# An LSTM recurrence on one core: the three groups of output slices become 1, 1 and 2 wide, the pair last

**Profile.** The page is one execution under the profiler, slowest core; times in us unless marked ns, Lnnn a source line. Parts: engine busy times, 40 slices in busy tenths (PEclk is TensorE's granted clock), DMA queues, the critical chain, the costliest instruction groups (busy, mean ns, idle before and its releaser), DMA issues.

```text
span 7610.6 us, 478139 instructions
## 1 busy us (share of the span) xinstructions
PE 5553.7 (73%) x206857; PEld 4384.7 (58%) x206857; DVE 5873.0 (77%) x43694; ACT 2756.7 (36%) x18896; POOL 62.9 (1%) x38
## 2 busy tenths in 40 slices
PE   8877777777777777777777777777777777777776
PEld 4345555555555555555565555565555555555555
DVE  6977777777777777777777777777777777777777
ACT  2123333333333333333333333333333333333333
POOL 0110000000000000000000000000000000000000
PEclk9989999999999999999999999999999999999999
DMA  2000000000000000000000000000000000000000
GB/s 83 0 28 9 6 8 9 7 9 9 9 6 8 9 7 9 9 9 6 9 9 7 9 9 9 6 9 9 7 9 9 9 6 9 9 7 9 9 9 7
DMA packets 83020, 78.19 MB, mean 10 GB/s; under 512 B 69941, under 2 KB 69961, under 8 KB 79689
## 3 DMA queue, kind: packets, MB, share of 16 engines
q1 hardware_dynamic: 80674, 45.63, 2.2%
q10 hardware_dynamic: 40, 0.01, 0.0%
HBM read 19.94 MB, written 8.39 MB: 4 GB/s over the span
## 4 chain that ended last, share of the span: by engine, by line
DVE 53%; PE 43%; issue 4%; DMA 0%; ACT 0%; DVEq 0%; SPq 0%; ACTq 0%
PE ps L702 34%; DVE work L533 22%; DVE pre L537 8%; DVE gc L546 7%; DVE uv L542 6%; PE ps L661 4%; DVE work L561 3%; DVE work L557 2%; PE ps L615 2%; DVE work L550 2%; PE ps L650 1%; DVE pair_a L465 1%; PE ps L670 0%; DMA work<-in_x_dram 0%; DVE work L489 0%
## 5 line engine op out<-in xcount | busy, mean ns | idle before, releaser
L702 PE MATMUL ps<-wh_parts,work 128*32 128x256 f16 (+1 forms) x196608 | 4029.5, 238 | 1818.3 <-DVE work L561 1817.5
L702 PEld LDWEIGHTS ps<-wh_parts,work 128*32 128x32 f16 x196608 | 3579.1, 97 | 2511.6 <-DVE work L561 2404.1
L533 DVE STREAM_TRANSPOSE work<-ps 128x128 f32<-128x128 f32 (+1 forms) x6144 | 1983.7, 348 | 1474.3 <-PE ps L702 1474.1
L374 ACT ACTIVATE gc<-pre 128x6 f32<-128x6 f32 (+1 forms) x6144 | 1253.4, 204 | 4334.8 <-DVE pre L537 4334.8
L382 ACT ACTIVATE tanh_c<-gc 128x2 f32<-128x2 f32 (+1 forms) x6144 | 1220.5, 199 | 104.2 <-DVE gc L546 26.6
L561 DVE SCALAR_TENSOR_TENSOR work<-work 128x2 f16<-128x2 f32 (+1 forms) x6144 | 979.1, 159 | 70.8
L546 DVE SCALAR_TENSOR_TENSOR gc<-uv 128x2 f32<-128x2 f32 (+1 forms) x6144 | 961.5, 156 | 70.8
L557 DVE TENSOR_TENSOR work<-gc,tanh_c 128x2 f32<-128x2 f32 (+1 forms) x6144 | 978.3, 159 | 34.0 <-PE ps L670 26.2
L378 ACT ACTIVATE gc<-pre 128x2 f32<-128x2 f32 (+1 forms) x6144 | 964.6, 188 | 0.0
L550 DVE SCALAR_TENSOR_TENSOR work<-gc,tanh_c 128x2 f16<-128x2 f32 (+1 forms) x6144 | 963.2, 157 | 0.3
L542 DVE SCALAR_TENSOR_TENSOR uv<-gc 128x4 f32<-128x4 f32 (+1 forms) x6144 | 921.9, 150 | 0.0
(11 more groups left out here) (73 smaller groups left out, 848.9 us busy)
## 6 DMA issues: line engine op xcount, KB each, us to landing
work<-xT SPq DMA_DIRECT2D x66, 256.0 KB, 3.0
work<-in_x_dram SPq DMA_DIRECT2D x8, 1024.0 KB, 6.4
out_dram<-work SPq DMA_DIRECT2D x64, 128.0 KB, 2.3
wx_sb<-in_L_cond_Wh_dram SPq DMA_DIRECT2D x1, 4096.0 KB, 16.9
wx_sb<-in_L_cond_Wx_dram SPq DMA_DIRECT2D x4, 1024.0 KB, 4.9
wh_parts<-in_L_cond_W_f_dram SPq DMA_DIRECT2D x1, 1024.0 KB, 5.6
wh_parts<-in_L_cond_W_i_dram SPq DMA_DIRECT2D x1, 1024.0 KB, 8.1
wh_parts<-in_L_cond_W_h_dram SPq DMA_DIRECT2D x1, 1024.0 KB, 10.3
```

The costliest lines, as they stand in the source:

```text
L374: act.activation(gc[:, lo:hi, 0:6], pre[:, lo:hi, 0:6], ACT.Tanh, scale=unscale_half)\
L533: ins = dve.transpose(turned_gates[:, lo * P:lo * P + cols], ps8[:, g, 0:cols])
L702: ins = pe.matmul(ps8[32 * j:32 * j + 32, g, 0:(hi - lo) * P], h_cols[:, k, t % INJECT, :], whm_of[:, k, part, j, lo:hi, :], start=False, ...
```

**Timings so far.**

| | us |
|---|---|
| median of 3 runs | 7603.44 (7600.91 to 7603.91) |
| profiled execution, its own time | 7612.79 |
| its span | 7610.6 |
| PE busy | 5553.7 (73%) |
| PE weight loads busy | 4384.7 (58%) |
| DVE busy | 5873.0 (77%) |
| ACT busy | 2756.7 (36%) |

**Reference program.**

```python
x = x + _L0_cond_ref(x, cond_1024, ...)    # gated linear recurrence over 2048 steps, (2, 2048, 512)

xW = jnp.einsum('ntd,dg->ntg', x, Wx) + b
def step(carry, xw_t):
    prev_h, prev_c = carry
    a = xw_t + prev_h @ Wh                 # (2, 512) @ (512, 2048)
    i = sigmoid(a[:, :H]); f = sigmoid(a[:, H:2*H])
    o = sigmoid(a[:, 2*H:3*H]); g = tanh(a[:, 3*H:])
    next_c = f * prev_c + i * g
    next_h = o * jnp.tanh(next_c)
    return ((next_h, next_c), next_h)
x = x + scan(step)                         # 2048 steps, batch of 2
```

**Patch.** The groups become 1, 1 and 2 slices, and the three orders are written anew. The step starts with the products of group 1's h; group 1's outputs are complete first, then group 0's, and the pair's last. `h_cols` holds two time slots of 64 columns in place of eight of 32; a step loads a window of 32 columns that puts h at the rows of that step. Step t's rows in the eight-step block are renumbered. `gc`, `pre` and `uv` are laid out gate by gate inside a group, so that operations on the pair run over contiguous elements. `FOLD` is 1 for every group, so `cols_of` and `fold_of` give the same matmul shapes as before, and the branches for a fold of 2 are not taken. The eight stores of the next round's x product (ScalarE) move from steps 56 to 62 to steps 60, 61 and 62, as 3, 3 and 2. The injection is still every eighth step.

```diff
-SLICES = ((0, 2), (2, 3), (3, 4))
+SLICES = ((0, 1), (1, 2), (2, 4))
+
+FOLD = (1, 1, 1)
...
-STORE_FIRST = GROUP - INJECT
-
-
-PE_ORDER = [(0, 0), (0, 1), (1, 1), (0, 2), (1, 0), (1, 2), (2, 2), (2, 1), (2, 0)]
-DVE_ORDER = [("tr", 0), ("tr", 1), ("sum", 0), ("sum", 1), ("tr", 2), ("mul", 0), ("sum", 2), ("cell", 0),
-             ("mul", 1), ("cell", 1), ("mul", 2), ("h", 0), ("high", 0), ("cell", 2), ("low", 0), ("high", 1),
-             ("h", 1), ("high", 2), ("low", 1), ("h", 2), ("low", 2)]
-ACT_ORDER = [("gates", 0), ("sig", 0), ("gates", 1), ("gates", 2), ("tanh", 0), ("tanh", 1), ("sig", 1),
+STORE_FIRST = GROUP - 4
+H_AT = 32
+
+
+PE_ORDER = [(2, 1), (1, 1), (0, 1), (1, 0), (2, 0), (1, 2), (0, 0), (0, 2), (2, 2)]
+DVE_ORDER = [("tr", 1), ("sum", 1), ("tr", 0), ("sum", 0), ("mul", 1), ("tr", 2), ("cell", 1), ("mul", 0),
+             ("sum", 2), ("cell", 0), ("h", 1), ("high", 1), ("mul", 2), ("low", 1), ("cell", 2), ("high", 0),
+             ("h", 0), ("low", 0), ("h", 2), ("high", 2), ("low", 2)]
+ACT_ORDER = [("gates", 1), ("gates", 0), ("sig", 1), ("tanh", 1), ("gates", 2), ("tanh", 0), ("sig", 0),
              ("sig", 2), ("tanh", 2)]
...
-        gates_rows = turned_gates.rearrange("p (n r) -> p n r", r=32)
-        h_cols = work[:, 4608:5120].bitcast(F16).rearrange("p (k t c) -> p k t c", k=NK, t=INJECT)
-        pre = sb("pre", [P, NK, GATES * BATCH], F32)
-        gc = sb("gc", [P, NK, (GATES + 1) * BATCH], F32)
-        uv = sb("uv", [P, NK, 2 * BATCH], F32)
+        h_cols = work[:, 4608:4864].bitcast(F16).rearrange("p (k t c) -> p k t c", k=NK, t=2)
+        pre_all = sb("pre_all", [P, NK * GATES * BATCH], F32)
+        gc_all = sb("gc_all", [P, NK * (GATES + 1) * BATCH], F32)
+        uv_all = sb("uv_all", [P, NK * 2 * BATCH], F32)
...
+        def group(g):
+            lo, hi = SLICES[g]
+            n, w = hi - lo, (hi - lo) * BATCH
+            return lo, hi, n, w, gc_all[:, lo * 10:hi * 10], pre_all[:, lo * 8:hi * 8], uv_all[:, lo * 4:hi * 4]
+
+        def row_of(t, g, q):
+            if FOLD[g] == 2:
+                return 8 * (t % 4) + 2 * q
+            return 8 * (t % 8 // 2) + 2 * (t % 2)
...
                         if what == "gates":
                             wait_dve(act, t, ("sum", g))
-                            act.activation(gc[:, lo:hi, 0:6], pre[:, lo:hi, 0:6], ACT.Tanh, scale=unscale_half)\
+                            act.activation(gc[:, 0:3 * w], pre[:, 0:3 * w], ACT.Tanh, scale=unscale_half)\
...
-                    row, next_row = t % INJECT, (t + 1) % INJECT
+                    now = (t + 1) % 2
                     for what, g in DVE_ORDER:
-                        lo, hi = SLICES[g]
-                        cols = GATES * NC * (hi - lo)
+                        lo, hi, n, w, gc, pre, uv = group(g)
+                        cols = n * P // FOLD[g]
+                        o = gc[:, 4 * w:5 * w].rearrange("p (k b) -> p k b", b=BATCH)
+                        high = h_cols[:, lo:hi, now, H_AT:H_AT + 2]
...
                             wait_dve(dve, t, ("tr", g))
-                            rows = gates_rows[:, lo * GATES:hi * GATES]
-                            ins = dve.tensor_tensor(
-                                pre[:, lo:hi, :].rearrange("p k (g b) -> p (k g) b", b=BATCH),
-                                rows[:, :, 4 * row:4 * row + 2], rows[:, :, 4 * row + 2:4 * row + 4], ALU.add)
+                            rows = turned_gates[:, lo * P:lo * P + cols].rearrange("p (c r) -> p c r", r=32)
+                            if FOLD[g] == 1 and n == 2:
+                                into = pre.rearrange("p (c k b) -> p k c b", k=n, b=BATCH)
+                                rows = rows.rearrange("p (k c) r -> p k c r", k=n)
+                            else:
+                                into = pre.rearrange("p (c r) -> p c r", c=GATES * n // FOLD[g])
+                            row = row_of(t, g, 0)
+                            ins = dve.tensor_tensor(into, rows[..., row:row + 2 * FOLD[g]],
+                                                    rows[..., row + 4:row + 4 + 2 * FOLD[g]], ALU.add)
...
-                for g, (lo, hi) in enumerate(SLICES):
-                    for j in range(NJ):
-                        pe.matmul(ps8[32 * j:32 * j + 32, g, 0:(hi - lo) * P], pick[:, t // INJECT, :],
-                                  xg_of[:, j, lo:hi, :], start=True, stop=False,
-                                  tile_position=(0, 32 * j), skip_group_check=True)
+                for g in range(NG):
+                    f = FOLD[g]
+                    if t % (8 // f) == 0:
+                        for q in range(f):
+                            at = 2 * (f - 1) - 2 * q
+                            for j in range(NJ):
+                                pe.matmul(ps8[32 * j:32 * j + 32, g, 0:cols_of(g)],
+                                          pick[f][:, t // (8 // f), at:at + 32], fold_of(xg_of[:, j], g, q),
+                                          start=(q == 0), stop=False, tile_position=(0, 32 * j), skip_group_check=True)
...
-                    if t % INJECT == 0:
-                        wait_dve(pe, t - 1, *(("tr", g) for g in range(NG)))
+                    if any(t % (8 // f) == 0 for f in FOLD):
+                        wait_dve(pe, t - 1, *(("tr", g) for g in range(NG) if t % (8 // FOLD[g]) == 0))
...
                         for k in range(*SLICES[kg]):
                             for part in range(2):
                                 last = at == LAST[g] and k == SLICES[kg][1] - 1 and part == 1
-                                for j in range(NJ):
-                                    ins = pe.matmul(ps8[32 * j:32 * j + 32, g, 0:(hi - lo) * P],
-                                                    h_cols[:, k, t % INJECT, :],
-                                                    whm_of[:, k, part, j, lo:hi, :],
-                                                    start=False, stop=last, tile_position=(0, 32 * j),
-                                                    skip_group_check=True)
-                                    if last and j == NJ - 1:
-                                        ins.then_inc(pe_gates[s], 1)
+                                for q in range(FOLD[g]):
+                                    window = H_AT - row_of(t, g, q)
+                                    for j in range(NJ):
+                                        ins = pe.matmul(ps8[32 * j:32 * j + 32, g, 0:cols_of(g)],
+                                                        h_cols[:, k, t % 2, window:window + 32],
+                                                        fold_of(whm_of[:, k, part, j], g, q), start=False,
+                                                        stop=last and q == FOLD[g] - 1, tile_position=(0, 32 * j),
+                                                        skip_group_check=True)
+                                        if last and q == FOLD[g] - 1 and j == NJ - 1:
+                                            ins.then_inc(pe_gates[s], 1)
...
-STORES = {STORE_FIRST + n: (n,) if n < 6 else (6, 7) for n in range(7)}
+STORES = {STORE_FIRST: (0, 1, 2), STORE_FIRST + 1: (3, 4, 5), STORE_FIRST + 2: (6, 7)}
+
+
+def cols_of(g):
+
+    return (SLICES[g][1] - SLICES[g][0]) * P // FOLD[g]
+
+
+def fold_of(strip, g, q):
+
+    lo, hi = SLICES[g]
+    if FOLD[g] == 1:
+        return strip[:, lo:hi, :]
+    if hi - lo == 2:
+        return strip[:, lo + q, :]
+    return strip[:, lo, q * (P // 2):(q + 1) * (P // 2)]
```

More of the change, by code:

```diff
@@ L35 @@
 BLOCK = 2 * HALF
-INJECT = 8
 N_VEC = NW * NK + BATCH * NK
@@ L86, in build @@
         identf = sb("identf", [P, P], F32)
-        pick = sb("pick", [P, GROUP // INJECT, 4 * INJECT], F32)
+        pick = {f: sb(f"pick{f}", [P, GROUP * f // 8, 32 + 2 * (f - 1)], F32) for f in sorted(set(FOLD))}
         ones = sb("ones", [1, P], F32)
@@ L266, in _ @@
             pool.memset(identf[:, :], 0.0).then_inc(consts, 1)
-            pool.memset(pick[:, :, :], 0.0).then_inc(consts, 1)
+            for made in pick.values():
+                pool.memset(made[:, :, :], 0.0).then_inc(consts, 1)
             pool.memset(ones[:, :], 1.0).then_inc(consts, 1)
-            pool.wait_ge(consts, 3)
+            pool.wait_ge(consts, 2 + len(pick))
             pool.affine_select(out=identf[:, :], in_=identf[:, :], compare_op=ALU.not_equal, fill=1.0,
                                base=0, pattern=[[-1, P]], channel_multiplier=1).then_inc(consts, 1)
-            pool.wait_ge(consts, 4)
+            pool.wait_ge(consts, 3 + len(pick))
             for b in range(BATCH):
-                for r in range(INJECT):
-                    pool.tensor_copy(pick[:, :, 4 * r + b],
-                                     identf[:, b * GROUP + r:(b + 1) * GROUP:INJECT]).then_inc(consts, 1)
+                for f, made in pick.items():
+                    for r in range(8 // f):
+                        row = (8 * r + 2) if f == 2 else 8 * (r // 2) + 2 * (r % 2)
```

(34 more changed lines are left out.)

**After the run.** The edit cost 2.3% of the run time.

The changed kernel takes 7774.84 us, the median of four runs (7767.05 to 7785.78); the kernel before, beside it, 7602.5 us. The ratio is 1.0228, with a 95% interval of 1.0216 to 1.0241: slower by about 172 us.

A forecast was written before the change was run, and what follows sets the result against it. The prediction took a loop-carried chain through TensorE, VectorE and ScalarE to bound the kernel. Steps of 3.41 against 3.38 us added about 45 us and the injection about 55 us, giving 7700 us, range 7590 to 7810.

The forecast's parts named there:

- a loop from h through TensorE to VectorE and back: Whole step: a loop-carried chain, not an engine's load, bounds the kernel; a plain step is 3.38 us before the change.
- From the first matmul to the first transpose: TensorE's stretch of a step: the same 72 of 128 units, so 1.22 us stays or falls to about 1.18.
- The pair's low half 0.03 us late: End of VectorE's work in a step: the pair, now last, delivers its low half about 0.03 us after TensorE wants it.
- From the first transpose to the first low half: VectorE's stretch of a step: two narrow transposes and the pair's precede the first cell update; 1.94 us becomes about 1.98.
- The injection falls into the chain: Every eighth step: waiting for the wide last transpose puts 0.2 to 0.25 us into the chain, 256 times, about 55 us.
- The rival that would have made it faster: VectorE reaches the one-slice group's low half 0.1 us sooner; steps 3.31 us, kernel near 7510 us; chance of faster 0.18.
- 45 us for the plain steps: Step length: 3.41 against 3.38 us, 0.02 to 0.03 us more over 2048 steps, about 45 us.

**Why the prediction was right, and where its terms were off.**

**The main cause.** The largest part of the loss, half of what a plain step grew (36 of 72 ns), is that the pair's h is made last. A group's low half is the second fp16 half of its h, the last thing that VectorE writes for it; the pair's now comes too late for TensorE, which stands still ahead of its last batch before the first group is complete. Before the change there were about 0.13 us to spare there. The last low half starts 0.81 us after the first one in place of 0.64. With it made 0.07 us earlier, by leaving out its dependence on the high half, the changed kernel's ratio to the one before fell from 1.0228 to 1.0120, about 82 us of 172; in the traces the plain steps account for 60 us of that. One added small VectorE operation ahead of it cost nothing before the change (ratio 0.9994) and 80 us after it (1.0333). Three of them in the kernel before gave a ratio of 1.0251, so a late last low half can by itself cost as much as the whole change. The other half of a plain step's growth is three smaller pieces (12, 10 and 14 ns), and a fourth, 20 us in all, comes in the steps with an injection; these are read from the traces alone.

**That the time is set by a loop from h through TensorE to VectorE and back, not by an engine's load: right.** The work is the same, 478139 instructions in both, and VectorE, the busiest in both by the profile's shares (77%, then 79%), took one more operation in every step of the kernel before for nothing. The Trainium skill, "Perfetto Trace Analysis", section "Identifying the Most-Contended Engine", says to optimise the engine of the highest occupancy first. Here the measurement differs: the busiest engine could take more work for nothing, and only what stands ahead of a half of h that TensorE waits for counts. The Trainium skill, "Perfetto Trace Analysis", section "Optimization Strategy", looks for the gaps of an engine and asks which semaphore each waits for. In this trace that leads to the right place: TensorE's gap ahead of a step, 0.82 us, is ended by VectorE's write of the low half.

**From the first matmul to the first transpose, 1.22 us or 1.18: the step that failed.** The prediction took columns alone: 72 units of 128 columns before and after, so no change, or a gain because the last matmul is narrow; its sum used 1.18. It measured 1.28 us. The gain does not exist: the first transpose starts 226 ns after the place where the next batch starts, with wide matmuls last and with narrow ones. And a narrow matmul costs more per column, 112 ns for eight against 109 for the same columns in wide ones. The 72 units were 40 matmuls and are now 56, which gives 1007 ns against 995, 12 ns. The Trainium skill, "TensorE: Matmul & The Clock Gate", section "Wait — 56ns, not 53.3ns?", states about 2.5 ns for each matmul over its columns' time at 2.4 GHz. An estimate from that figure, if four strips side by side count as one matmul, is two times 55.8 or 112 ns for eight narrow ones and two times 109.2 or 218 ns for eight wide ones. The trace agrees: 112 and 218 ns, at a mean granted clock of 0.989. The rest of the growth is waiting: 36 ns for the pair's low half (27 of standing still, and the eight matmuls behind the wait 10 ns slower) and 10 ns for group 0's.

**The pair's low half 0.03 us late: right in kind and about right in size.** It costs 0.036 us in the median step, 74 us over 2048 steps. The prediction gave the 0.03 without its working, and it comes on top of a first stretch that it had 0.06 us too short, so the close size is partly luck. What was not counted is the 0.010 us that the matmuls with group 0's low half lose, 20 us: it arrives just when it is wanted (0.235 + 0.217 us after the first matmul, against 0.453).

**From the first transpose to the first low half, growing from 1.94 to 1.98 us: right in sign.** It measured 1.96, and 2.171 against 2.157 us from the first transpose to TensorE's next start, 0.014 us or 29 us in all. The four terms (the pair's low half, group 0's, the narrow matmuls, VectorE) add up to the step: 36 + 10 + 12 + 14 = 72 ns, and 3.450 - 3.378 = 0.072 us. The prediction had 0.02 to 0.03 us.

**The injection falls into the chain for 0.2 to 0.25 us, 256 times: right in kind, too large.** The prediction took it that the injection, which waits for all transposes, just fitted before. In two of the seven steps of a round it does, with 0.11 us to spare: it starts 1.16 us after the first transpose, and the next step's first matmul is on time 1.00 us later (at 4020.92), where 0.89 us would do, which is what it takes in the other five (timeline around an injection, L661):

```profile
4018.76 0.65 DVE L533 STREAM_TRANSPOSE work<-ps 128x256 f32<-128x256 f32 x2 [0.64 <-PE ps L702]
...
4019.92 1.08 PE L661 MATMUL ps<-work,pick 128*32 128x256 f32 x24 [0.42 <-DVE uv L542]
```

In the other five a matmul of the next round's product (L650) keeps TensorE busy beyond the last transpose. The injection starts at 1.29 us, and the next step 0.02 us late:

```profile
3964.70 0.65 DVE L533 STREAM_TRANSPOSE work<-ps 128x256 f32<-128x256 f32 x2 [0.64 <-PE ps L702]
...
3965.36 0.70 PE L650 MATMUL ps<-wx_sb,work 128*128 128x256 f32 x2
...
3965.99 1.08 PE L661 MATMUL ps<-work,pick 128*32 128x256 f32 x24
...
3966.88 1.95 PE L702 MATMUL ps<-wh_parts,work 128*32 128x256 f16 x96
```

In the kernel after (L689) it starts 1.43 us after the first transpose in all seven, since the pair's transpose now ends last, 0.27 us later than before, as forecast:

```profile
4036.97 2.00 PE L731 MATMUL ps<-wh_parts,work 128*32 128x256 f16 x96 [0.82 <-DVE work L586]
...
4038.25 0.32 DVE L551 STREAM_TRANSPOSE work<-ps 128x128 f32<-128x128 f32 x1 [0.52 <-PE ps L731]
...
4039.19 0.44 DVE L551 STREAM_TRANSPOSE work<-ps 128x256 f32<-128x256 f32 x1
...
4039.68 1.08 PE L689 MATMUL ps<-work,pick 128*32 128x128 f32 x24
...
4040.58 1.95 PE L731 MATMUL ps<-wh_parts,work 128*32 128x256 f16 x96
```

So it comes only 0.27 or 0.14 us later than it did, and 0.11 us of the 0.27 were spare. From first matmul to first matmul it is 3.61 us, 0.16 more than a plain step, and of that 0.06 is not lost: each low half is there when it is wanted, the 96 matmuls take 1.95 us again and nothing is waited for. The step is 0.10 us longer than a plain one (0.01 before), in 224 steps, for the first step of a round has other limits: 20 us and not 55.

**The rival that would have made it faster** was that VectorE reaches the first low half 0.1 us sooner, as a narrow transpose comes first. It does not: of the 0.14 us by which the first transpose is shorter (312 against 450 ns) nothing is left once the second transpose, two sums, a product and the pair's transpose have been issued ahead of the first cell update, which starts 1.31 us after the first transpose where it started 1.21 before. The time, 7775 us, lies in the range, 75 us above the 7700 that was forecast; but the forecast had 45 us for the plain steps and 55 for the injection, where the traces show some 147 and 20. That two terms that far off add up to a time that near is in part luck.

**That the new layout of the gates and the sliding window of h cost nothing** was taken for granted and holds: with the old groups and orders in the new layout the kernel took 7615.51 us, a ratio of 1.0000, and with only the layout of the gates put back in the changed kernel the ratio was 1.0233, no better than the change's 1.0228.

**What adds up.** The 1760 plain steps are 0.072 us longer each, 126 us, and the 224 steps with an injection 0.161 us (mean), 36 us, of which 20 are the injection's own and the rest a plain step's growth. The ends of the rounds and the first part of the kernel (a first transpose at 496.1 us of the span in place of 500.7) take some 9 off: 153 against 154 us of span. Those 9 us are not put down to the change: in the six other kernels profiled the first transpose came at 492.8 to 497.3 us, whatever their orders, and the ends of the rounds vary as told below. The timed runs differ by 172 us, the profiled ones by 18 less, because the profiled execution of the changed kernel was the fastest of its four and that of the kernel before slower than its timed runs.

**What to carry to other kernels.**

In a loop that hands its state round between engines, list for every part of the state when it is made and when the consumer wants it; the slack is the difference. Here the widest part, made last, used it up. To find whether an operation matters, add a copy of a small one ahead of it: it cost 0 us of 7610 where there was slack and 80 us where there was none, whatever the engine's load said. Count matmuls as well as columns when groups are reordered: the same columns before the first result were 40 matmuls and became 56.

**What was not expected of the hardware.**

The duration that the profile gives a small VectorE operation depends on what stands around it. The pair's sum shows 133 ns as the third operation behind two transposes and 176 ns behind other work, and its product 132 against 167 ns, with either layout. Independent small operations of this kind start 0.07 to 0.08 us apart though each shows 0.15 us or more, and one that needs the last one's result starts 0.18 to 0.20 us after it (0.18 us from the pair's high half to its low half in the kernel after).

The ends of a round vary between kernels whose loops do the same work in the same order. The last step, which holds the wait for the loop's next round, is 0.32 us shorter after the change (7.64 against 7.96) and the first 0.12 us longer; but the last step took 8.02, 7.97 and 8.01 us in the three other kernels with the new orders, and 7.91 and 7.99 us in those with the old orders and at most one operation added. So no other kernel repeats the 0.32 us, with the new orders or without. What makes them vary, no run tells.
